# Four unrolled expert units of a fused attention and mixture-of-experts kernel run as round zero of the loop over weight slots

### What does this kernel compute?

```python
def _L0_xattn_ref(x, w1, v1, w2):          # all three are ctx
    x1 = jnp.einsum('eth,efh->etf', x, w1)
    x2 = jnp.einsum('eth,efh->etf', x, v1)
    h = jax.nn.gelu(x1, approximate=True) * x2
    return jnp.einsum('etf,efh->eth', h, w2)

def _L0_ffn_ref(h, router_w, w1, b1, w2, b2):
    x = h.reshape(-1, d)                   # 800 x 512
    logits = x @ router_w                  # 16 experts
    assign = jnp.argmax(logits, axis=-1)
    w = jax.nn.sigmoid(jnp.take_along_axis(logits, assign[:, None], axis=1)[:, 0])
    hh = jax.nn.gelu(jnp.einsum('nd,edf->nef', x, w1) + b1, approximate=False)
    all_out = jnp.einsum('nef,efd->ned', hh, w2) + b2
    out = jnp.take_along_axis(all_out, assign[:, None, None], axis=1)[:, 0, :]
    return (out * w[:, None]).reshape(b, s, d)

x = x + _L0_xattn_ref(_layernorm(x), ctx_1024, ctx_1024, ctx_1024)
x = x + _L0_ffn_ref(_layernorm(x), router_w, w1, b1, w2, b2)
```

### What was edited?

TensorE's four unrolled units are gone: the loop over slots starts one round earlier, with the borders of round zero (one unit for each of four experts, none for the fifth) written as constants into a table `border`, behind which VectorE writes the borders of the 16 experts. Every body reads its two borders there. In the last round only slot 0's body runs. The routing of the last sequence is moved ahead of unit 1 on TensorE and VectorE. VectorE's and ScalarE's loops, which were written out once per expert, become one loop each, with the expert's biases addressed by a register. GpSimd's eight tails for the eight remainders become one loop with branches inside each step.

```diff
@@ -200,15 +200,8 @@

-        def units_of_experts(eng, unit_of):
-
-            begin = 0
-            for e in range(E):
-                end = end_of(eng, e)
-                with eng.Fori(begin, end) as i:
-                    unit_of(e, i)
-                begin = end
-            return begin
+        def border_at(eng, n):
+            return eng.value_load(border[0:1, bass.ds(n, 1)], min_val=1, max_val=MOST + EARLY + 1)

@@ -465,51 +458,35 @@

-            first_layer(1, 0, 0)
             transpose_x2(NB - 1)
-            first_layer(1, 0, 1)
-            residual(1)
             logits(NB - 1)
...
             ranks(NB - 1)
-            second_layer(1, 0)
-            first_layer(2, 1, 0)
-            first_layer(2, 1, 1)
-            residual(2)
-            second_layer(2, 1)
-            all_slots()
-            first_layer(3, 2, 0)
-            first_layer(3, 2, 1)
-            residual(3)
-            second_layer(3, 2)
-            first_layer(4, 3, 0)
-            first_layer(4, 3, 1)
-            residual(4)
-            second_layer(4, 3)
-
-            def ends_at(e):
-                return pe.value_load(ends[0:1, bass.ds(e, 1)], min_val=1, max_val=MOST)
-
-            def unit_of(e, i):
-                v = pe.snap(i + (EARLY + 1))
+
+            def unit_of(e, v):
                 first_layer(v, e, 0)
...

-            pe.wait_ge(s_ends, 1)
-            first_end = end_of(pe, 0)
-            with pe.Fori(0, first_end) as i:
-                unit_of(0, i)
-            with pe.Fori(0, E - 1, SLOTS) as first:
-                begin = ends_at(first)
-                for k in range(SLOTS):
-                    slot = (1 + k) % SLOTS
-                    turn = pe.snap(first // SLOTS * 16 + (16 if slot else 32))
-                    end = ends_at(first + (k + 1))
-                    with pe.Fori(begin, end) as i:
-                        unit_of((slot, turn), i)
-                    begin = end
+            def body(first, k):
+                begin = border_at(pe, pe.snap(first + k))
+                end = border_at(pe, pe.snap(first + (k + 1)))
+                turn = pe.snap((first // SLOTS * 4 + SLOTS) // SLOTS * 16)
+                with pe.Fori(begin, end) as v:
+                    unit_of((k, turn), v)
+
+            with pe.Fori(0, SLOTS + E, SLOTS) as first:
+                body(first, 0)
+                with pe.If(first < E):
+                    pe.wait_ge(s_ends, 1)
+                    body(first, 1)
+                    with pe.If(first < 1):
+                        all_slots()
+                    body(first, 2)
+                    body(first, 3)
+                    with pe.If(first > 0):
+                        body(first, SLOTS - 1)

@@ -549,20 +526,18 @@
             copy_rows(x2T, p_t, s_x2ps, s_x2T, NB - 1)
+            gate_tanh(NB - 1)
             gelu_unit(1, 0)
-            gate_tanh(NB - 1)
             gelu_unit(1, 1)
...

-            def unit_of(e, i):
-                v = act.snap(i + (EARLY + 1))
+            act.wait_ge(s_ends, 1)
+            past = act.value_load(border[0:1, SLOTS + E:SLOTS + E + 1], min_val=E + EARLY + 1, max_val=MOST + EARLY + 1)
+            with act.Fori(EARLY + 1, past) as v:
                 gelu_unit(v, 0)
                 gelu_unit(v, 1)
-
-            act.wait_ge(s_ends, 1)
-            units_of_experts(act, unit_of)

@@ -677,6 +652,8 @@
                 dve.wait_ge(s_plan, 5)
+                nc.vector.tensor_scalar(border[:, SLOTS + 1:SLOTS + 1 + E], cinc[:, :], float(EARLY + 1), None, ALU.add
+                                        ).then_inc(s_ends, 1)
                 nc.vector.tensor_copy(ends[:, 0:E], cinc[:, :]).then_inc(s_ends, 1)
@@ -729,6 +706,16 @@
                 nc.vector.transpose(xT[:, :], tb[:, :]).then_inc(s_xT, 1)
+
+            def b1_of(e):
+                if isinstance(e, int):
+                    return b1s[:, e, :]
+                return b1s[:, :, :].rearrange("p e c -> p (e c)")[:, bass.ds(dve.snap(e * KF), KF)]
+
+            def b2_of(e):
+                if isinstance(e, int):
+                    return b2s[:, e, :]
+                return b2s[:, :, :].rearrange("p e c -> p (e c)")[:, bass.ds(dve.snap(e * P), P)]

@@ -737,14 +724,14 @@
                                         hb0[half].rearrange("p (n t) -> p n t", n=KH),
-                                        b1s[:, e, :].rearrange("p (n h) -> p h n", h=2)[:, half, :].unsqueeze(2
-                                                               ).to_broadcast([P, KH, U]), ALU.add).then_inc(s_hb[half], 1)
+                                        b1_of(e).rearrange("p (n h) -> p h n", h=2)[:, half, :].unsqueeze(2
+                                                           ).to_broadcast([P, KH, U]), ALU.add).then_inc(s_hb[half], 1)

...
                 nc.vector.transpose(rT[:, :], rb[:, :])
-                nc.vector.scalar_tensor_tensor(out=res[:, :], in0=b2s[:, e, :], scalar=row_of(j)(P + 3, 1), in1=p_r,
+                nc.vector.scalar_tensor_tensor(out=res[:, :], in0=b2_of(e), scalar=row_of(j)(P + 3, 1), in1=p_r,
                                                op0=ALU.mult, op1=ALU.add).then_inc(s_res, 1)
@@ -761,6 +748,8 @@
             nc.vector.memset(blank[:, :], 0.0)
+            for n in range(SLOTS + 1):
+                nc.vector.memset(border[:, n:n + 1], min(n, EARLY) + 1)
             nc.vector.memset(first_area[3 * U:P, 0:XR * D + D], 0.0).then_inc(s_zero, 1)
@@ -804,13 +793,13 @@

-            hidden(1, 0, 0)
             route(NB - 1)
-            hidden(1, 0, 1)
-            turn_tokens(s_tb, 1)
             place_rows(NB - 1)
...
             plan_ends()
+            hidden(1, 0, 0)
+            hidden(1, 0, 1)
+            turn_tokens(s_tb, 1)
             residual(0, 1, 0)
@@ -839,18 +828,20 @@

-            def unit_of(e, i):
-                v = dve.snap(i + (EARLY + 1))
-                finish(i + (EARLY - 1), v)
-                hidden(v, e, 0)
-                hidden(v, e, 1)
-                dve.wait_ge(s_rows, v)
-                fetch(i + (EARLY + 1), s_tb)
-                turn_tokens(s_tb, v)
-                residual(i + EARLY, v, e)
-
-            total = units_of_experts(dve, unit_of)
-            finish(total + (EARLY - 1), dve.snap(total + (EARLY + 1)))
+            dve.wait_ge(s_ends, 1)
+            with dve.Fori(0, E) as e:
+                begin = border_at(dve, dve.snap(e + SLOTS))
+                end = border_at(dve, dve.snap(e + (SLOTS + 1)))
+                with dve.Fori(begin, end) as v:
+                    finish(v + (RING - 2), v)
+                    hidden(v, e, 0)
+                    hidden(v, e, 1)
+                    dve.wait_ge(s_rows, v)
+                    fetch(v, s_tb)
+                    turn_tokens(s_tb, v)
+                    residual(v + (RING - 1), v, e)
+            past = border_at(dve, SLOTS + E)
+            finish(past + (RING - 2), past)

@@ -882,23 +873,29 @@

+            def arrived(i, r):
+                pool.wait_ge(s_g[r], number(2 * i + (16 - 2 * r)))
+
             def landed(i, r):
-                pool.wait_ge(s_g[r], number(2 * i + (16 - 2 * r)))
+                arrived(i, r)
                 pool.sem_inc(s_rows, 1)

-            def step(i, r, ahead=True):
+            def step(i, r, ahead, behind):

                 nc.gpsimd.tensor_copy(at[r % 2][:, :], lin[:, bass.ds(i, 1)]).then_inc(s_at, 1)
-                if ahead:
-                    nc.gpsimd.tensor_copy(idx[r % Q][:, :], lin[:, bass.ds(pool.snap(i + RING), 1)]).then_inc(s_idx, 1)
+                nc.gpsimd.tensor_copy(idx[r % Q][:, :], lin[:, bass.ds(pool.snap(i + RING), 1)]).then_inc(s_idx, 1)
                 pool.wait_ge(s_at, pool.snap(i + 1))
...
                 put_out(i + EARLY, r % Q, at[r % 2][:, :])
-                if ahead:
-                    pool.wait_ge(s_idx, pool.snap(i + 1))
+                pool.wait_ge(s_idx, pool.snap(i + 1))
+                pool.sem_inc(s_apart_p, 1)
+                with pool.If(i < ahead):
+                    gather(r, idx[r % Q][:, :])
+                with pool.If(i < behind):
+                    arrived(i + (RING - 3), (r + RING - 3) % RING)
                     pool.sem_inc(s_apart_p, 1)
-                    gather(r, idx[r % Q][:, :])
+                pool.sem_inc(s_rows, 1)

@@ -943,30 +940,23 @@

-            pool.wait_ge(s_ends, 2)
+            pool.wait_ge(s_ends, 3)
             ahead = pool.value_load(ends[0:1, E:E + 1], min_val=E - RING, max_val=MOST - RING)
-            left = pool.snap(ahead % RING)
-            whole = pool.snap(ahead // RING * RING)
-
-            def tail(n):
-
-                for r in range(n):
-                    step(whole + r, r)
-                    landed(whole + (r + RING - 3), (r + RING - 3) % RING)
-                for r in range(n, n + RING):
-                    step(whole + r, r % RING, False)
-                    if r + RING - 3 < n + RING:
```

(30 more changed lines are left out.)

### What does the profiler show before the change?

One profiled execution on the slowest core, in us unless ns is written; L12 is line 12 of the kernel. 1 busy time (PEld: TensorE's weight loads), 2 busy tenths in 40 slices (PEclk: granted clock), 3 DMA queues, 4 the chain that ended last, 5 costly groups with the idle time before them and its releaser, 6 DMA issues.

```text
span 288.7 us, 12177 instructions
## 1 busy us (share of the span) xinstructions
PE 239.0 (83%) x5034; PEld 196.8 (68%) x5035; DVE 147.7 (51%) x547; ACT 40.1 (14%) x108; POOL 92.2 (32%) x141
## 2 busy tenths in 40 slices
PE   0499999999999999877697779869999799999900
PEld 0486785948668595776596669758888688788700
DVE  3133452726345746784364446645666556656610
ACT  0411211112121112101010011101111010111100
POOL 1001120203112052226554335454555115543510
PEclk9999999999999999999989999999999999999985
DMA  6999999999999999999719999999999999999200
GB/s 237 316 356 366 341 282 267 408 315 377 354 343 375 360 360 403 420 419 415 272 44 397 414 413 417 416 410 413 417 416 415 415 420 414 415 417 413 92 18 1
DMA packets 19572, 99.33 MB, mean 344 GB/s; under 512 B 3944, under 2 KB 4400, under 8 KB 11220
## 3 DMA queue, kind: packets, MB, share of 16 engines
q1 hardware_dynamic: 16852, 93.91, 85.7%
q0 software_dynamic: 2688, 5.03, 4.8%
HBM read 96.06 MB, written 3.82 MB: 346 GB/s over the span
## 4 chain that ended last, share of the span: by engine, by line
PE 63%; DMA 20%; issue 7%; DVE 4%; SPq 1%; ACT 1%; POOL 1%; DVEq 0%; POOLq 0%; ACTq 0%
PE bank L422 16%; PE bank L395 16%; PE bank L318 12%; PE bank L330 11%; DMA area<-in_w 10%; DMA area<-in_ctx_rest 9%; PE bank L404 2%; PE bank L346 1%; DMA first_area<-in_x 1%; PE bank L340 1%; PE bank L307 1%; PE bank L366 1%; DVE first_area L764 1%; ACT L518 0%; SPq L240 0%
## 5 line engine op out<-in xcount | busy, mean ns | idle before, releaser
L395 PE MATMUL bank<-W_early,xT 128*32 128x128 f32 x1600 | 50.8, 277 | 12.3 <-issue 12.3
L422 PE MATMUL bank<-W_early,unit 128*32 128x128 f32 x1600 | 50.7, 275 | 7.6 <-issue 6.5
L395 PEld LDWEIGHTS bank<-W_early,xT 128*32 128x32 f32 x1600 | 43.5, 111 | 17.5 <-issue 17.0
L422 PEld LDWEIGHTS bank<-W_early,unit 128*32 128x32 f32 x1600 | 43.6, 110 | 14.2 <-issue 13.6
L318 PE MATMUL bank<-xnT,area 128*128 128x100 f32 (+1 forms) x384 | 49.1, 281 | 1.9 <-ACT xnT L518 1.9
L318 PEld LDWEIGHTS bank<-xnT,area 128*128 128x128 f32 (+1 forms) x384 | 46.3, 194 | 5.8 <-issue 3.5
L330 PE MATMUL bank<-area,hidT 128*100 128x512 f32 (+1 forms) x96 | 44.1, 597 | 1.3 <-DMA area<-in_ctx_rest 1.3
L872 POOL DMA_INDIRECT out<-first_area,at x28 | 28.2, 1008 | 37.4 <-DVE first_area L756 18.9
L535 ACT ACTIVATE unit<-unit 128x128 f32<-128x128 f32 x64 | 19.8, 310 | 135.4 <-DVE unit L738 130.3
L736 DVE STREAM_TRANSPOSE unit<-bank 128x128 f32<-128x128 f32 x64 | 20.2, 316 | 25.8 <-PE bank L395 25.7
L330 PEld LDWEIGHTS bank<-area,hidT 128*100 128x100 f32 (+1 forms) x96 | 14.8, 167 | 19.6 <-issue 17.3
(11 more groups left out here) (97 smaller groups left out, 215.7 us busy)
## 6 DMA issues: line engine op xcount, KB each, us to landing
W_early<-in_w SPq DMA_DIRECT2D x52, 1024.0 KB, 17.3
area<-in_w SPq DMA_DIRECT2D x12, 1024.0 KB, 27.2
area<-in_ctxT_a SPq DMA_DIRECT2D x8, 768.0 KB, 10.6
area<-in_ctx_main SPq DMA_DIRECT2D x8, 768.0 KB
area<-in_ctxT_b SPq DMA_DIRECT2D x8, 676.0 KB, 11.1
area<-in_ctx_main SPq DMA_DIRECT2D x8, 512.0 KB
rows<-xw POOLq DMA_DIRECT2D x8, 206.2 KB, 7.4
first_area<-in_x SPq DMA_DIRECT2D x8, 192.0 KB
```

Of the source, the lines that this page charges most:

```text
L395: last = nc.tensor.matmul(p_hh[half][U * q:U * q + U, :], xT[:, U * k:U * k + U], w[:, q, KH * half:KH * half + KH], start=(k == 0), stop= ...
L422: last = nc.tensor.matmul(p_y[U * q:U * q + U, 0:P], hT[:, c, :], W2[slot][:, c, P * q:P * q + P], start=(c == 0), stop=(c == KF - 1), til ...
```

### What were the times without the change?

| what | value |
| --- | --- |
| time, median of 3 runs | 293.16 us (292.22 to 293.6) |
| profiled execution, its own time | 290.48 us |
| span of its trace | 288.7 us |
| TensorE matmul busy | 239.0 us (83%) |
| VectorE busy | 147.7 us (51%) |
| GpSimd busy | 92.2 us (32%) |
| first layer of all loop units on slots 0 to 3, L395 | 1600 matmuls, 50.8 us |
| transpose L736, bias L738, gelu L535, mean of one | 316, 293, 310 ns |
| data moved, slices 22 to 37 of 40 (7.2 us each) | 397 to 420 GB/s |
| data moved, slice 21 | 44 GB/s |

### What happened to the run time?

The kernel now needs 5.9% more time.

The changed kernel takes 310.73 us (median of 10 runs, 306.24 to 312.96), the kernel before 292.83 us in runs beside it (10 runs). The ratio is 1.0592, 95% interval 1.0523 to 1.0661: slower by about 18 us, outside the predicted range. From there to the end of the span it takes 192.8 us (310.9 - 118.1), before 174.2: 18.6 us more.

What follows compares the result with a forecast made beforehand. The prediction took weight transfers to bound the second half, starting when slot 0 comes free. Its terms, +3.7 +1.2 -0.5 = +4.4 us and a small part for border reads and address arithmetic, gave 297.5 us, range 290.5 to 303.

Steps and rivals of the forecast that it cites:

- Slower, through a later release of slot 0: Second half: its end moves with the moment slot 0 comes free, which the change delays; chance 0.66 for slower.
- Its rival: Before 149.65: code arrival sets round zero, pauses shrink, slot 0 comes free 4 us sooner, 289 us; faster given 0.2.
- The routing ahead of unit 1: Before the first transfer: VectorE plans the ends before unit 1's hidden values, so its second layer starts 3.7 us later.
- The jump back to slot 0's body: End of round zero: a return to the loop's head showed 1.72 us, an ordinary change of expert 0.46; +1.2 us.
- The second border read and VectorE's address arithmetic: Two border reads per body, and address arithmetic ahead of each bias: a small part that no row prices.
- Transfers bound the second half: After slot 0 comes free: transfers at about 415 GB/s until the end, so TensorE stalls there are worth little.
- The pauses in mid-body: TensorE in expert 3's first pass: a 1.92 us pause waiting for nothing shown; removing such pauses gains at most 0.5 us.

### Why was the prediction wrong?

**The main cause.** The change made the way into a body of the expert loop longer, on TensorE and on VectorE, and put the four early units, which had been straight code, behind it as well; TensorE goes through 20 such bodies. Each now reads two borders from memory instead of one, at about 303 ns a read and 156 ns for each piece of address arithmetic. The pause at a change of expert rose from about 0.5 us to between 1.24 and 1.57, and the pauses ahead of all first layers from 13.8 to 32.1 us. From the end of attention on, the changed kernel's trace is 18.6 us longer than that of the kernel before: 12.2 us up to the first weight transfer of the second half and 6.4 behind it. With the four units and the last routing written out again, and nothing else, the kernel took 301.89 us; with one border read per body on TensorE and VectorE's loop written out again, and nothing else, 298.95. With all of these it took 293.36 us beside 291.22 before the change (ratio 1.0018, 0.9961 to 1.0075): together these parts are the whole loss, as far as that interval can tell.

**Slower, through a later release of slot 0: right in direction.** From the end of attention to the first weight transfer of the second half it took 47.3 us after the change and 35.1 before it. The prediction had put this delay at 4.9 us (3.7 for the moved routing, 1.2 for the jump back); it was 12.2. Its rival, that pauses for code would shrink with the compact loop and free slot 0 sooner, was not borne out: the four units of round zero had 5.5 us of pauses ahead of their first layers, where the unrolled ones had had 4.4 us of pauses with nothing shown to wait for.

**The routing ahead of unit 1, 3.7 us of which little is regained: wrong, and this was the largest term.** With the units written out but the routing still moved ahead, the second layer of unit 1 did start 3.3 us later than with the routing put back, so that far the size held. But the first transfer went out 36.8 us after attention against 36.7. Of the 3.3 us, 2.0 were made good by the start of unit 5. The other 1.3 are luck of the clock: from there to the transfer the granted clock was 1.00 in one trace and 0.77 in the other. The reason given also failed. It was not VectorE's planning that held unit 1: in the changed kernel VectorE had written the ends and then stood idle for 0.47 us until TensorE's half layer arrived, since TensorE itself began only after the routing's last matmuls, after a pause of 1.45 us at the loop's entry, and at the lower clock (3.64 us for a first layer that takes 1.95).

**The jump back to slot 0's body, 1.2 us more than a change of expert: mis-sized.** The pause ahead of unit 5 was 5.06 us. In the same trace one branch takes 3.31 us: in round zero the fifth body is skipped, and the jump over it takes 3,312 ns where falling through takes 74. The three later jumps back have pauses of 1.72 us, where those before the change had 1.65 and 1.72. With the units written out there is no such branch, and the pause ahead of unit 5 is 1.86 us.

**The second border read and VectorE's address arithmetic, called a small part that no row prices: these were terms that mattered.** The sequencers' rows of the kernel before do price a read: 18 border reads on TensorE with a median of 302 ns, address arithmetic of 151 ns. The changed kernel makes 40 reads where 25 do with one border per body; 15 reads with their arithmetic, 0.46 us each, are 6.9 us. Taking them away regained 5.5 us from the end of attention on; writing VectorE's loop out again regained 4.0; both together 11.7. The reading that left them out was a reading of engine rows only.

**Transfers bound the second half, so stalls after the first transfer are worth little: true of the kernel before, not of the changed one.** The two were nearly balanced: before the change TensorE waited for weights only 0.48 us near the end. Pauses longer by 0.8 us at each change of expert, and 0.17 us ahead of each second layer, made TensorE the slower of the two. From the first transfer to the end it took 145.5 us, before 139.1, and no wait for weights is left in the trace. One border read per body and VectorE's loop put back brought it to 136.6 us with waits of 0.60 and 1.06 us for weights, 298.95 us in all: the transfers bound again.

**Two causes that hide each other in part.** One border read on TensorE alone left the ratio at 1.0616, VectorE's loop put back alone at 1.0594; the changed kernel has 1.0592. Both together gave 1.0290. The first two intervals reach more than a point to either side, so a gain of a few us stays hidden in them. The traces are finer: counted from the end of attention, one to a kernel, the first regained 5.5 us, the second 4.0 and both 11.7. At a change of expert TensorE paused about 1.3 us ahead of its first layer, and VectorE 2.25 us between its last and its next operation; these end at about the same time, so that taking one away lets part of the other show. With TensorE's pauses ahead of first layers cut by 10.1 us in all, 4.7 us turned up ahead of the second layers instead.

**The pauses in mid-body that the change should have removed** did go: the bodies of experts 2 and 3 have none inside in their first later pass. They were given half a microsecond; what their going was worth was not tried apart.

**What stays open.** Of the 10.5 us that the loop costs in the head (the stretch from the end of attention to the first transfer), about 2.3 us are the second border reads (the head was 45.0 us with one read per body). The skipped body's branch, 3.31 us, is read off its row; no run took it away alone. How the remaining 5 us divide between the first reads and the lower clock after each pause was not tried apart.

### What carries over to other kernels?

A loop over runtime bounds costs the engine a chain of reads and address arithmetic at each entry, and here that chain cost more than the compact code saved; carry one loop's end as the next one's beginning, and read the sequencer's rows, not only the engines', before folding straight code into a loop. Where two engines meet at a border, price the border on both: taking the delay from one alone lets part of the other's show, and a ratio with an interval of a point may show nothing of the gain; count the trace from the end of a stage that the change leaves alone. A bound that holds by half a microsecond, as the transfers did here, is no reason to count stalls of the other engine as free.

### What did the runs show of the hardware that was not expected?

A taken forward branch over one body (272 matmul and weight-load records of TensorE) took 3,312 ns in the changed kernel and 2,097, 3,760 and 3,640 ns in three others that keep it; not taken it took 74 to 83 ns. The length of the jump does not explain it: in the last round of the changed kernel one branch jumps over four bodies, to the end of the loop, and took 236 ns. That end had been run before; in round zero it had not. That the slow branch waits for code is not shown. In the 3.4 us of it one packet of the instruction queues is recorded, but so is one in the 6 us ahead of it. The Trainium skill, page "Runtime: NRT & Kernel Launch", section "Instruction fetch mechanics", says that a taken branch to code outside the two pages held must first have the page fetched by DMA. The trace fits that, with 3.31 us for the branch. The Trainium skill, page "Advanced Engine Details and Errata", section "Control Flow Timing", gives about 108 ns for a compare-and-branch; here the rows of TensorE's loops and branches in the changed kernel show 74 to 237 ns for all but this one.

After the 5.06 us without a matmul, the next first layer took 3.30 us, mostly at the lower of the two levels (1.2 GHz, a granted clock of 0.57 in that stretch), and from 152.85 to 165.38 us the mean granted clock was 0.86, against 0.98 in the rest. After the pauses of 1.24 to 1.72 us of the later rounds, every first layer took 1.95 or 1.96 us at the higher level (granted clock 1.00 from 169 to 298 us).
